# An expert feed-forward layer in a two-layer decoder: intermediate width 704 laid out as 768 with zeros

## The chip, the core and the metric

The kernel runs as one launch on one core of a Trainium2 chip. The time is the device time of the launch in microseconds (us). Before the change it is 1408.85 us, the median of three runs (1405.96 to 1409.43).

## What is computed

Eight sequences of 256 tokens of width 256 go through two post-norm decoder layers. Each layer has a self-attention, a cross-attention and a feed-forward block, and after each block `x = layernorm(x + block(x))`. The last block is the one that the change touches, an expert layer:

```python
def _L1_ffn_ref(inputs, w1, w3, w2):          # inputs (8, 256, 256)
    D_MODEL, D_FF, N_EXPERTS = 256, 704, 8
    B, T, D = inputs.shape
    E = w1.shape[0]
    C = T // E                                 # 32 tokens of each sequence per expert
    x = inputs.reshape(B, E, C, D)
    gate = jnp.einsum('becd,edf->becf', x, w1)
    up = jnp.einsum('becd,edf->becf', x, w3)
    h = jax.nn.silu(gate) * up
    out = jnp.einsum('becf,efd->becd', h, w2)
    return out.reshape(B, T, D)
...
x = _layernorm(x + _L1_ffn_ref(x, L1_ffn_w1, L1_ffn_w3, L1_ffn_w2), axis=-1)
```

All weights and activations of this block are float32.

## The kernel before, in words

Each engine walks a fixed list of stages, written out by hand in the strings `PE_ORDER`, `ACT_ORDER`, `DVE_ORDER` and `POOL_ORDER`. The engines meet through semaphores: `full[b]` and `drained[b]` for each of the eight PSUM banks, and single ones such as `moe_tanh` and `moe_gate`. Sequences follow each other, with the stages of neighbouring sequences interleaved. Behind them comes the expert layer. Its first experts lie between the last stages of sequence 7, and from about 1320 us on the experts are alone.

The expert layer is 16 runs, numbered 0 to 15 in `MOE_RUN`. A run is one expert with 128 tokens (32 of each of four sequences): experts 0 to 7 for the first four sequences, then 7 to 0 for the others. A run has these stages:

- `mx`: the 128 x 256 token tile is transposed on TensorE (line 1425) and copied to `xT` by ScalarE (line 958).
- `mg.0`, `mg.1`, `mg.2`: the six 128-wide slices of the intermediate width, two in a stage. For a slice, w1 and w3 are each applied in two matmuls (256 input rows, two at 128). The weights are the stationary operand and the 128 tokens stream. A stage is so eight matmuls, and in the trace each float32 matmul is two records, so 16 records. 704 is five slices of 128 and one of 64: the second slice of `mg.2` has 64 stationary columns. I call it the *gate tail* below.
- ScalarE takes tanh of half the gate (lines 968 and 969, or 971), and VectorE makes `silu(gate) * up` of it in two steps (lines 1218 to 1225, or 1229 and 1232). For `mg.0` and `mg.1` that is one ScalarE and two VectorE instructions of 128 x 256. For `mg.2` it is twice as many, of 128 x 128 and of 64 x 128.
- `md`: six matmuls (12 records) with the hidden slices stationary and w2 streaming, 256 columns. In the sixth only 64 rows are contracted, the *down tail*. VectorE then adds the residual and makes the statistics (lines 1236 to 1239), GpSimd the inverse deviation (849, 850), VectorE normalises (`mz`, line 1244), and SyncE stores the result.

All these matmuls go through the helper `product` and carry its line, 1273. The lists keep some distance: `mg` of run i+1 often stands between `mg.2` and `md` of run i.

Expert weights have three slots in `w_area`. SyncE loads an expert with four DMAs (`expert_weights`, lines 640 to 642): w1 and w3 (128 partitions, two rows of 704 floats each), the first 640 rows of w2, and its last 64 rows. There are 13 loads; runs 8 to 10 find their expert still in a slot. The load for run i+3 is issued once VectorE has emptied the bank of `md` of run i, and `mg.0` of the run waits for all of it (line 1435's stage, on `w_in`). SyncE also issues the token loads and the result stores, in one queue and in program order.

Of the kernel before, what the change touches and what calls it, by code (L numbers as in the profile page):

```python
# [9 lines left out]
ALU = mybir.AluOpType  # L10
ACT = mybir.ActivationFunctionType
AX = mybir.AxisListType

P = 128
# [11 lines left out]
E = 8  # L26
F = 704
FT = -(-F // P)
FR = F - (FT - 1) * P
TE = N // E  # L30
BIG = 3.0e38
MAGIC = 12582912.0
# [336 lines left out]
def decoder_kernel(nc, x_d, ctx_d, padm_d, subm_d, wqkv0_d, wout0_d, wq_d, bq_d, wk_d, bk_d, wv_d, bv_d,  # L369
# [3 lines left out]
    with ctx:  # L373
# [11 lines left out]
        wk = w_area[:, 10240:12288].rearrange("p (k n) -> p k n", k=KT)  # L385
        wv = w_area[:, 12288:14336].rearrange("p (k n) -> p k n", k=KT)
        wo = w_area[:, 14336:16384].rearrange("p (k n) -> p k n", k=HP)
        EW = 2 * KT * F + FT * D
        w1 = [w_area[:, i * EW:i * EW + KT * F].rearrange("p (k n) -> p k n", k=KT) for i in range(MOE_SLOTS)]
        w3 = [w_area[:, i * EW + KT * F:i * EW + 2 * KT * F].rearrange("p (k n) -> p k n", k=KT) for i in range(MOE_SLOTS)]  # L390
        w2 = [w_area[:, i * EW + 2 * KT * F:(i + 1) * EW].rearrange("p (k n) -> p k n", k=FT) for i in range(MOE_SLOTS)]
        wqkv1 = sb("wqkv1", [P, KT, 3 * D])
        wout1 = sb("wout1", [P, KT, D])
        wqy = sb("wqy", [P, KT, D])
# [214 lines left out]
        def slot_loads(i):  # L609

            return sum(MOE_SLOT[k] == MOE_SLOT[i] for k in MOE_LOADS if k <= i)

        def width(j):
            return P if j < FT - 1 else FR

        def tiles(part):

            return [2 * int(part), 2 * int(part) + 1]

        def halves(b):  # L620

            return b[:, :].rearrange("p (j s n) -> p j s n", j=2, s=2)
# [5 lines left out]
        def tok(i):  # L628

            return slice(i * P, (i + 1) * P)  # L630
# [4 lines left out]
        def expert_weights(sp, i):  # L635

            slot, e = MOE_SLOT[i], MOE_RUN[i][1]
            main = (FT - 1) * P
            for dst, src in ((w1[slot], w1_d), (w3[slot], w3_d)):
                sp.dma_start(dst, src[bass.ds(e, 1)].rearrange("o (k p) n -> p (o k) n", p=P)).then_inc(w_in[slot], 16)  # L640
            sp.dma_start(w2[slot][:, 0:FT - 1, :], w2_d[bass.ds(e, 1), 0:main].rearrange("o (k p) n -> p (o k) n", p=P)).then_inc(w_in[slot], 16)
            sp.dma_start(w2[slot][0:FR, FT - 1, :], w2_d[bass.ds(e, 1), main:F].rearrange("o p n -> p (o n)")).then_inc(w_in[slot], 16)

        def passed(eng):

# [217 lines left out]
        def _(act):  # L863

            def stages(order):
# [8 lines left out]
                for stage, n, pair in order:  # L874
# [84 lines left out]
                    if kind == "mg":  # L959

                        k = 3 * n + int(part)
                        if k > 1:
                            before = divmod(k - 2, 3)
                            emptied(act, before[0], kind, str(before[1]))
                        b, done = filled(act, n, kind, part)
                        gate = halves(b)[:, :, 0, :]
                        if part == "2":
                            nc.scalar.activation(sg[k % 2][:, 0, :], gate[:, 0, :], ACT.Tanh, scale=0.5)
                            nc.scalar.activation(sg[k % 2][0:FR, 1, :], gate[0:FR, 1, :], ACT.Tanh, scale=0.5).then_inc(moe_tanh, 1)
                        else:  # L970
                            nc.scalar.activation(sg[k % 2][:, :, :], gate, ACT.Tanh, scale=0.5).then_inc(moe_tanh, 1)
                    if stage == "tp":
                        copy_out(n, stage, "out", oTT[h][:, :, :], "p (k n) -> p k n", k=KT)

# [4 lines left out]
        def _(dve):  # L979
# [33 lines left out]
            def stages(order):  # L1013

                for stage, n, pair in order:
# [194 lines left out]
                    if kind == "mg":  # L1210

                        k = 3 * n + int(part)
                        b = bank[bank_of(n, kind, part)]
                        done = drained[bank_of(n, kind, part)]
                        gate, up = halves(b)[:, :, 0, :], halves(b)[:, :, 1, :]
                        dve.wait_ge(moe_tanh, k + 1)
                        if part == "2":
                            nc.vector.scalar_tensor_tensor(out=sg[k % 2][:, 0, :], in0=sg[k % 2][:, 0, :], scalar=1.0, in1=gate[:, 0, :],
                                                           op0=ALU.add, op1=ALU.mult)
                            nc.vector.scalar_tensor_tensor(out=sg[k % 2][0:FR, 1, :], in0=sg[k % 2][0:FR, 1, :], scalar=1.0, in1=gate[0:FR, 1, :],  # L1220
                                                           op0=ALU.add, op1=ALU.mult).then_inc(moe_gate, 1)
                            dve.wait_ge(moe_gate, k + 1)
                            nc.vector.scalar_tensor_tensor(out=hT[h][:, FT - 2, :], in0=sg[k % 2][:, 0, :], scalar=0.5, in1=up[:, 0, :],
                                                           op0=ALU.mult, op1=ALU.mult)
                            nc.vector.scalar_tensor_tensor(out=hT[h][0:FR, FT - 1, :], in0=sg[k % 2][0:FR, 1, :], scalar=0.5, in1=up[0:FR, 1, :],  # L1225
                                                           op0=ALU.mult, op1=ALU.mult).then_inc(done, 1)
                        else:
                            j = tiles(part)[0]
                            nc.vector.scalar_tensor_tensor(out=sg[k % 2][:, :, :], in0=sg[k % 2][:, :, :], scalar=1.0, in1=gate,
                                                           op0=ALU.add, op1=ALU.mult).then_inc(moe_gate, 1)  # L1230
                            dve.wait_ge(moe_gate, k + 1)
                            nc.vector.scalar_tensor_tensor(out=hT[h][:, j:j + 2, :], in0=sg[k % 2][:, :, :], scalar=0.5, in1=up,
                                                           op0=ALU.mult, op1=ALU.mult).then_inc(done, 1)
                    if stage == "md":
                        b, done = filled(dve, n, stage, "out")
                        nc.vector.tensor_tensor(xe[n % TOKEN_SLOTS], b[:, 0:D], xe[n % TOKEN_SLOTS], ALU.add).then_inc(done, 1)
# [20 lines left out]
        def _(pe):  # L1257
            mm, tr = nc.tensor.matmul, nc.tensor.transpose

            def stages(order):  # L1260
# [22 lines left out]
                for stage, n, pair in order:  # L1283
# [143 lines left out]
                    if kind == "mg":  # L1427

                        slot = MOE_SLOT[n]
                        if part == "0":  # L1430
                            pe.wait_ge(w_in[slot], 64 * slot_loads(n))
                        b, done = claim(pe, n, kind, part, [("mx", "out")] if part == "0" else [])
                        for c, j in enumerate(tiles(part)):
                            for s, wx in enumerate((w1[slot], w3[slot])):
                                out = halves(b)[0:width(j), c, s, :]
                                last = product(out, [(wx[:, kt, j * P:j * P + width(j)], xeT[h][:, kt, :]) for kt in range(KT)])
                        last.then_inc(done, 1)
                    if stage == "md":
                        slot = MOE_SLOT[n]
                        b, done = claim(pe, n, stage, "out", [("mg", str(p)) for p in range(3)])  # L1440
                        product(b[:, 0:D], [(hT[h][0:width(j), j, :], w2[slot][0:width(j), j, :]) for j in range(FT)]).then_inc(done, 1)
                    if stage == "tf":
                        pe.wait_ge(qn_ready, n + 1)
                        b, done = claim(pe, n, stage, "out")
# [151 lines left out]
```

## Time and profile before

| | |
|---|---|
| median of three runs | 1408.85 us |
| the profiled execution's own time | 1409.65 us |
| its span, first to last instruction | 1407.6 us |
| TensorE busy, share of the span | 94% |
| mean granted TensorE clock | 0.984 |

The profile is of one execution. Around its span lie 2.05 us (1409.65 - 1407.6) in which no instruction of the kernel runs. The durations of TensorE records overlap, since matmuls are pipelined and their ends are modelled: what one costs in a stream is the distance from its start to the next start, its *pitch*, not its duration. A merged row gives the start of its first record and the count, so a pitch is the distance between the starts of two rows divided by the count of the first. In the shape column, 128\*64 means 128 array rows by 64 array columns in use. A number in brackets behind a row is idle time of that engine just before it, and what ended it.

### The profile page before, as it was taken

To read this page: it belongs to the slowest core of one execution; us is meant where nothing else is said; L and a number is where in the kernel's file an instruction comes from. 1 tells how busy PE (TensorE), PEld (TensorE's weight loads), DVE (VectorE), ACT (ScalarE), POOL (GpSimd) and SP (SyncE) were. 2 spreads that over 40 slices of the span, in tenths; PEclk is the share of its full clock that TensorE was granted. 3 is DMA by queue.
4 is the path that set the end of the run, shared out by engine and by line. 5 is a ranking of instruction groups with operands and counts; after the bars stand their busy time and mean duration, and the time that the engine had idled before them with its cause. 6 is when DMAs were issued, how large, how long until landed. Compare 5 with 4: busy or idle time off the path is not lost.

```text
span 1407.6 us, 27354 instructions
## 1 busy us (share of the span) xinstructions
PE 1323.0 (94%) x10024; PEld 971.7 (69%) x10024; DVE 874.1 (62%) x2790; ACT 681.8 (48%) x2010; POOL 392.3 (28%) x548
## 2 busy tenths in 40 slices
PE   8899899998999999998999899988999899899897
PEld 6676676766776676757676676667675766787776
DVE  5646657685477747693677647683758455755443
ACT  3427426653574537571665447462756267226111
POOL 5434214232242225132333224222513231110000
PEclk9899999999999999999999999999999999999999
DMA  9100000000000000000000000000002021262172
GB/s 344 34 1 2 1 1 12 2 16 1 12 2 16 2 12 1 2 16 12 2 1 16 2 12 1 8 10 12 1 1 78 1 96 38 74 219 71 49 248 89
DMA packets 38933, 53.32 MB, mean 38 GB/s; under 512 B 4561, under 2 KB 29457, under 8 KB 38801
## 3 DMA queue, kind: packets, MB, share of 16 engines
q1 hardware_dynamic: 38800, 51.57, 11.1%
q8 instruction: 81, 1.33, 0.4%
q14 instruction: 52, 0.42, 0.1%
HBM read 47.37 MB, written 4.19 MB: 37 GB/s over the span
## 4 chain that ended last, share of the span: by engine, by line
PE 86%; DVE 7%; DMA 2%; issue 2%; ACT 2%; SPq 1%; POOL 0%; DVEq 0%; ACTq 0%; POOLq 0%
PE bank L1273 49%; PE bank L1388 11%; PE bank L1409 7%; PE bank L1348 5%; PE bank L1361 3%; PE bank L1371 2%; PE bank L1403 2%; PE bank L1267 2%; DMA r<-in_ctx 1%; PE bank L1490 1%; PE bank L1476 1%; DVE p_ring L1118 1%; SPq L663 1%; PE bank L1504 1%; DVE stats L1028 1%
## 5 line engine op out<-in xcount | busy, mean ns | idle before, releaser
L818 POOL TENSOR_SCALAR p_ring<-p_ring,rowinv 128x128 f32<-128x128 f32 (+1 forms) x256 | 202.7, 802 | 350.0 <-DVE rowinv L1130 349.8
L1273 PE MATMUL bank<-xT,w_area 128*128 128x256 f32 (+2 forms) x1536 | 291.7, 338 | 7.2 <-ACT xT L872 3.1
L1273 PEld LDWEIGHTS bank<-xT,w_area 128*128 128x128 f32 (+1 forms) x1536 | 232.3, 190 | 49.1 <-issue 27.5
L932 ACT ACTIVATE pt_area<-bank 128x512 f32<-128x512 f32 (+1 forms) x384 | 191.7, 557 | 136.7 <-PE bank L1388 136.1
L1388 PE MATMUL bank<-ident_s,p_ring 128*128 128x128 f32 x1408 | 193.7, 279 | 2.9 <-issue 2.0
L1388 PEld LDWEIGHTS bank<-ident_s,p_ring 128*128 128x128 f32 x1408 | 153.9, 141 | 47.8 <-issue 38.0
L1273 PE MATMUL bank<-w_area,o_area 128*128 128x256 f32 x704 | 162.0, 384 | 7.1 <-DVE o_area L1225 6.4
L1273 PEld LDWEIGHTS bank<-w_area,o_area 128*128 128x128 f32 x704 | 130.1, 190 | 32.3 <-issue 16.4
L917 ACT ACTIVATE p_ring<-p_ring,negmax 128x128 f32<-128x128 f32 (+1 forms) x256 | 112.8, 445 | 74.3 <-DVE negmax L1118 74.3
L1409 PE MATMUL bank<-pt_area,v_area 128*64 128x256 f32 (+1 forms) x1024 | 124.0, 366 | 3.2 <-ACT pt_area L932 3.1
L919 ACT ACTIVATE p_ring<-bank,negmax 128x256 f32<-128x256 f32 x256 | 117.9, 487 | 17.0 <-DVE negmax L1108 17.0
L921 ACT ACTIVATE p_ring<-p_ring,negmax 128x256 f32<-128x256 f32 x256 | 107.2, 501 | 29.9 <-DVE negmax L1118 29.9
L1108 DVE TENSOR_REDUCE negmax<-bank 128x2 f32<-128x512 f32 x128 | 82.4, 685 | 57.8 <-PE bank L1348 56.9
L872 ACT ACTIVATE v_area<-bank 128x512 f32<-128x512 f32 x72 | 43.2, 600 | 134.1 <-PE bank L1267 58.9
L1136 DVE TENSOR_SCALAR p_ring<-p_ring,rowinv 128x256 f32<-128x256 f32 x256 | 105.4, 453 | 4.0
L1118 DVE CUSTOM_DVE_ANT_0 p_ring<-bank,v_area 128x256 f32<-128x256 f32 x256 | 92.8, 419 | 15.0 <-PE bank L1371 10.5
L1409 PEld LDWEIGHTS bank<-pt_area,v_area 128*64 128x64 f32 x1024 | 63.5, 136 | 54.8 <-issue 35.4
L854 POOL TENSOR_SCALAR var_e<-mv 128x2 f32<-128x2 f32 x40 | 9.2, 230 | 321.2 <-DVE mv L1031 321.2
L809 POOL TENSOR_TENSOR qk_area<-o_area 128x256 f32<-128x256 f32 x64 | 46.8, 732 | 159.8 <-DVE o_area L1087 159.8
L1118 DVE CUSTOM_DVE_ANT_0 p_ring<-bank,mask 128x128 f32<-128x128 f32 (+1 forms) x256 | 75.3, 352 | 18.1 <-PE bank L1361 16.2
L1086 DVE TENSOR_TENSOR o_area<-bank,rope 128x512 f32<-128x512 f32 x64 | 44.0, 687 | 56.0 <-PE bank L1273 56.0
L1348 PE MATMUL bank<-qk_area 64*128 64x256 f32 x512 | 72.6, 402 | 0.0
(153 smaller groups left out, 1927.8 us busy)
## 6 DMA issues: line engine op xcount, KB each, us to landing
w_area<-in_w SPq DMA_DIRECT2D x26, 704.0 KB, 5.6
w_area<-in_w SPq DMA_DIRECT2D x13, 640.0 KB, 7.0
w_area<-in_wqkv SPq DMA_DIRECT2D x6, 512.0 KB, 6.5
x<-in_x SPq DMA_DIRECT2D x8, 256.0 KB, 2.7
r<-in_ctx SPq DMA_DIRECT2D x8, 256.0 KB, 2.8
x_by_expert<-xb SPq DMA_DIRECT2D x32, 64.0 KB, 1.7
out<-cT SPq DMA_DIRECT2D x64, 32.0 KB, 4.5
pad_i<-in_padm SPq DMA_DIRECT2D x8, 128.0 KB, 3.1
```

What stands on the lines that cost most here:

```text
L818: last = nc.gpsimd.tensor_scalar(p_ring[:, p, i, 0, 0:keys], p_ring[:, p, i, 0, 0:keys], rowinv[:, c, i, 0:1], None, ALU.mult)
L917: e = nc.scalar.activation(p[:, s, 0:keys], p[:, s, 0:keys], ACT.Exp, bias=bias, scale=-1.0, accum_out=total)
L919: e = nc.scalar.activation(p[:, s, :], bank[b][:, s * N:(s + 1) * N], ACT.Exp, bias=bias, accum_out=total)
L921: e = nc.scalar.activation(p[:, s, :], p[:, s, :], ACT.Exp, bias=bias, scale=-1.0)
L932: nc.scalar.activation(pt[:, slot, i, 0:cols], b[:, 0:cols], ACT.Copy).then_inc(done, 1)
L1108: nc.vector.tensor_reduce(least, two(b), AX.X, ALU.max, negate=True).then_inc(s_max, 1)
L1118: last = nc.vector.tensor_tensor_reduce(p[:, s, 0:keys], b[:, s * N:s * N + keys], mask, scale, BIG, ALU.add, ALU.min, least[:, s:s + 1])
L1136: last = nc.vector.tensor_scalar(p_ring[:, p, i, 1, :], p_ring[:, p, i, 1, :], rowinv[:, c, i, 1:2], None, ALU.mult)
L1273: last = mm(out, lhsT, rhs, start=(i == 0), stop=(i == len(pairs) - 1))
L1348: last = mm(b[:, qb * N:(qb + 1) * N], qkT[h][head, k, 0, tok(qb)], qkT[h][head, k, 1, :], start=True, stop=True)
L1388: last = tr(b[:, tok(col)], p_ring[:, slot, i, s, tok(kb)], ident[:, :])
L1409: last = mm(b[64 * s:64 * s + 64, q0:N], V[h][:, kb, (2 * k + s) * DH:(2 * k + s + 1) * DH], pt[:, slot, s, kb * N:kb * N + N - q0], start ...
```

## The change

The host hands w1 and w3 over as arrays of 768 columns and w2 as one of 768 rows, the last 64 zeros. On the chip every slice is a full one: the gate tail has 128 stationary columns, the down tail contracts 128 rows, and ScalarE and VectorE treat `mg.2` as they treat `mg.0` and `mg.1`. An expert is loaded with three DMAs, w1, w3 and w2 whole; `mg.0` waits for 48 instead of 64 counts for each load. A slot has 4608 instead of 4352 floats per partition. The stage lists are the same.

```diff
-FR = F - (FT - 1) * P
+FP = FT * P
...
-        EW = 2 * KT * F + FT * D
+        EW = 2 * KT * FP + FT * D
...
-            main = (FT - 1) * P
-            for dst, src in ((w1[slot], w1_d), (w3[slot], w3_d)):
+            for dst, src in ((w1[slot], w1_d), (w3[slot], w3_d), (w2[slot], w2_d)):
                 sp.dma_start(dst, src[bass.ds(e, 1)].rearrange("o (k p) n -> p (o k) n", p=P)).then_inc(w_in[slot], 16)
-            sp.dma_start(w2[slot][:, 0:FT - 1, :], w2_d[bass.ds(e, 1), 0:main].rearrange("o (k p) n -> p (o k) n", p=P)).then_inc(w_in[slot], 16)
-            sp.dma_start(w2[slot][0:FR, FT - 1, :], w2_d[bass.ds(e, 1), main:F].rearrange("o p n -> p (o n)")).then_inc(w_in[slot], 16)
...
-                        if part == "2":
-                            nc.scalar.activation(sg[k % 2][:, 0, :], gate[:, 0, :], ACT.Tanh, scale=0.5)
-                            nc.scalar.activation(sg[k % 2][0:FR, 1, :], gate[0:FR, 1, :], ACT.Tanh, scale=0.5).then_inc(moe_tanh, 1)
-                        else:
-                            nc.scalar.activation(sg[k % 2][:, :, :], gate, ACT.Tanh, scale=0.5).then_inc(moe_tanh, 1)
+                        nc.scalar.activation(sg[k % 2][:, :, :], gate, ACT.Tanh, scale=0.5).then_inc(moe_tanh, 1)
...
-                        if part == "2":
-                            nc.vector.scalar_tensor_tensor(out=sg[k % 2][:, 0, :], in0=sg[k % 2][:, 0, :], scalar=1.0, in1=gate[:, 0, :],
-                                                           op0=ALU.add, op1=ALU.mult)
-                            nc.vector.scalar_tensor_tensor(out=sg[k % 2][0:FR, 1, :], in0=sg[k % 2][0:FR, 1, :], scalar=1.0, in1=gate[0:FR, 1, :],
-                                                           op0=ALU.add, op1=ALU.mult).then_inc(moe_gate, 1)
-                            dve.wait_ge(moe_gate, k + 1)
-                            nc.vector.scalar_tensor_tensor(out=hT[h][:, FT - 2, :], in0=sg[k % 2][:, 0, :], scalar=0.5, in1=up[:, 0, :],
-                                                           op0=ALU.mult, op1=ALU.mult)
-                            nc.vector.scalar_tensor_tensor(out=hT[h][0:FR, FT - 1, :], in0=sg[k % 2][0:FR, 1, :], scalar=0.5, in1=up[0:FR, 1, :],
-                                                           op0=ALU.mult, op1=ALU.mult).then_inc(done, 1)
-                        else:
-                            j = tiles(part)[0]
-                            nc.vector.scalar_tensor_tensor(out=sg[k % 2][:, :, :], in0=sg[k % 2][:, :, :], scalar=1.0, in1=gate,
-                                                           op0=ALU.add, op1=ALU.mult).then_inc(moe_gate, 1)
-                            dve.wait_ge(moe_gate, k + 1)
-                            nc.vector.scalar_tensor_tensor(out=hT[h][:, j:j + 2, :], in0=sg[k % 2][:, :, :], scalar=0.5, in1=up,
-                                                           op0=ALU.mult, op1=ALU.mult).then_inc(done, 1)
+                        j = tiles(part)[0]
+                        nc.vector.scalar_tensor_tensor(out=sg[k % 2][:, :, :], in0=sg[k % 2][:, :, :], scalar=1.0, in1=gate,
+                                                       op0=ALU.add, op1=ALU.mult).then_inc(moe_gate, 1)
+                        dve.wait_ge(moe_gate, k + 1)
+                        nc.vector.scalar_tensor_tensor(out=hT[h][:, j:j + 2, :], in0=sg[k % 2][:, :, :], scalar=0.5, in1=up,
+                                                       op0=ALU.mult, op1=ALU.mult).then_inc(done, 1)
...
-                            pe.wait_ge(w_in[slot], 64 * slot_loads(n))
+                            pe.wait_ge(w_in[slot], 48 * slot_loads(n))
...
-                                out = halves(b)[0:width(j), c, s, :]
-                                last = product(out, [(wx[:, kt, j * P:j * P + width(j)], xeT[h][:, kt, :]) for kt in range(KT)])
+                                out = halves(b)[:, c, s, :]
+                                last = product(out, [(wx[:, kt, tok(j)], xeT[h][:, kt, :]) for kt in range(KT)])
...
-                        product(b[:, 0:D], [(hT[h][0:width(j), j, :], w2[slot][0:width(j), j, :]) for j in range(FT)]).then_inc(done, 1)
+                        product(b[:, 0:D], [(hT[h][:, j, :], w2[slot][:, j, :]) for j in range(FT)]).then_inc(done, 1)
...
-        "w1": arr("L1_ffn_w1"), "w3": arr("L1_ffn_w3"), "w2": arr("L1_ffn_w2"),
+        **{w: np.pad(arr(f"L1_ffn_{w}"), ((0, 0), (0, 0), (0, FP - F))) for w in ("w1", "w3")},
+        "w2": np.pad(arr("L1_ffn_w2"), ((0, 0), (0, FP - F), (0, 0))),
```

On TensorE the order of the instructions around runs 12 to 14 shows what stands there before. `w_area` is the weights, `xT` the transposed tokens, `o_area` the hidden slices; the shape is that of the output, so that the gate tails show as 64x128, while the down tails are hidden among the six 128x256 of each `md`.

```order
L1273 MATMUL bank<-w_area,o_area 128x256 x6
L1425 MATMUL bank<-ident_s,x 128x128 x2
L1425 MATMUL bank<-ident_s,r 128x128 x2
L1273 MATMUL bank<-xT,w_area 128x128 x20
L1273 MATMUL bank<-xT,w_area 64x128 x4
L1273 MATMUL bank<-xT,w_area 128x128 x16
L1273 MATMUL bank<-w_area,o_area 128x256 x6
```

The same place in the changed kernel:

```order
L1252 MATMUL bank<-w_area,o_area 128x256 x6
L1404 MATMUL bank<-ident_s,x 128x128 x2
L1404 MATMUL bank<-ident_s,r 128x128 x2
L1252 MATMUL bank<-xT,w_area 128x128 x40
L1252 MATMUL bank<-w_area,o_area 128x256 x6
```

The count of matmuls is the same, 40, and nothing has changed places; the four narrow ones have become full ones, and with them all 40 have one shape.

## Rows read from the trace of the kernel before

**Rows 1.** The page: busy time of each engine; shares of the chain that ended last.

```profile
PE 1323.0 (94%) x10024; PEld 971.7 (69%) x10024; DVE 874.1 (62%) x2790; ACT 681.8 (48%) x2010; POOL 392.3 (28%) x548
...
PE 86%; DVE 7%; DMA 2%; issue 2%; ACT 2%; SPq 1%; POOL 0%; DVEq 0%; ACTq 0%; POOLq 0%
```

**Rows 2.** The chain that ended last, from 1200 us: start us, us, what.

```profile
1224.13 0.44 DVE x L1236
...
1228.53 1.30 DVE qk_area L1187 x2
...
1285.58 0.43 DVE o_area L1232
...
1310.31 0.44 DVE r L1236
...
1318.27 2.05 DMA x<-x_by_expert
...
1339.96 17.38 PE bank L1273 x120
...
1387.10 0.28 ACT o_area L968
1387.38 0.15 ACT o_area L969
```

**Rows 3.** Timeline of PE, full shapes: start us, us, engine, line, what.

```profile
1245.74 3.74 PE L1273 MATMUL bank<-xT,w_area 128*128 128x128 f32 x32
1249.32 0.60 PE L1267 MATMUL bank<-ident_s,v_area 128*128 128x128 f32 x4
...
1266.58 1.89 PE L1273 MATMUL bank<-wvy,cT 128*128 128x256 f32 x8
1268.30 2.95 PE L1273 MATMUL bank<-w_area,o_area 128*128 128x256 f32 x12
```

**Rows 4.** Timeline of PE, md of run 13, mg.2 and mx after it.

```profile
1381.95 2.95 PE L1273 MATMUL bank<-w_area,o_area 128*128 128x256 f32 x12
1384.83 2.18 PE L1273 MATMUL bank<-xT,w_area 128*128 128x128 f32 x16
1386.93 0.44 PE L1425 MATMUL bank<-ident_s,r 128*128 128x128 f32 x2
```

**Rows 5.** Timeline of PEld (weight loads), same stretch.

```profile
1378.27 3.65 PEld L1273 LDWEIGHTS bank<-xT,w_area 128*128 128x128 f32 x32 [0.17 <-issue]
...
1384.20 0.29 PEld L1273 LDWEIGHTS bank<-w_area,o_area 64*128 64x128 f32 x2 [0.33 <-issue]
```

**Rows 6.** Weight loads by shape, 1203 to 1407 us: busy us, mean ns, idle before.

```profile
L1273 PEld LDWEIGHTS bank<-xT,w_area 128*128 128x128 f32 x640 | 76.2, 197 | 9.4 <-issue 8.9 <-DVE negmax L1118 0.4
...
L1273 PEld LDWEIGHTS bank<-xT,w_area 128*64 128x64 f32 x128 | 13.5, 136 | 1.9
```

**Rows 7.** Timeline of all engines, mg.1 and mg.2 of run 15, then md.

```profile
1394.83 0.38 ACT L971 ACTIVATE o_area<-bank 128x256 f32<-128x256 f32 x1 [4.38 <-PE bank L1273]
...
1395.70 0.42 DVE L1232 SCALAR_TENSOR_TENSOR o_area<-o_area,bank 128x256 f32<-128x256 f32 x1
...
1396.74 0.28 ACT L968 ACTIVATE o_area<-bank 128x128 f32<-128x128 f32 x1 [1.53 <-PE bank L1273]
...
1397.92 0.27 DVE L1225 SCALAR_TENSOR_TENSOR o_area<-o_area,bank 64x128 f32<-64x128 f32 x1
...
1398.35 3.02 PE L1273 MATMUL bank<-w_area,o_area 128*128 128x256 f32 x12 [1.70 <-DVE o_area L1225]
```

**Rows 8.** The load for run 12: issue, us to landing, and the stage that needs it.

```profile
1346.72 0.99 SPq L642 DMA_DIRECT2D w_area<-in_w  x1
...
w_area<-in_w SPq DMA_DIRECT2D x1, 64.0 KB, 7.2
...
1358.27 3.81 PE L1273 MATMUL bank<-xT,w_area 128*128 128x128 f32 x32 [0.57 <-ACT xT L958]
```

**Rows 9.** One stretch by windows: us, busy (x instructions) of PE to POOL, PEclk, DMA, GB/s.

```profile
1321.20:1324.60 3.40, 3.24 (x15) 3.27 (x16) 0.41 (x1) 0.02 (x1) 0.11 (x1) 0.50 0.08 17
```

More of the change, by code:

```diff
@@ L387, in decoder_kernel @@
         wo = w_area[:, 14336:16384].rearrange("p (k n) -> p k n", k=HP)
-        EW = 2 * KT * F + FT * D
-        w1 = [w_area[:, i * EW:i * EW + KT * F].rearrange("p (k n) -> p k n", k=KT) for i in range(MOE_SLOTS)]
-        w3 = [w_area[:, i * EW + KT * F:i * EW + 2 * KT * F].rearrange("p (k n) -> p k n", k=KT) for i in range(MOE_SLOTS)]
-        w2 = [w_area[:, i * EW + 2 * KT * F:(i + 1) * EW].rearrange("p (k n) -> p k n", k=FT) for i in range(MOE_SLOTS)]
+        EW = 2 * KT * FP + FT * D
+        w1 = [w_area[:, i * EW:i * EW + KT * FP].rearrange("p (k n) -> p k n", k=KT) for i in range(MOE_SLOTS)]
+        w3 = [w_area[:, i * EW + KT * FP:i * EW + 2 * KT * FP].rearrange("p (k n) -> p k n", k=KT) for i in range(MOE_SLOTS)]
+        w2 = [w_area[:, i * EW + 2 * KT * FP:(i + 1) * EW].rearrange("p (k n) -> p k n", k=FT) for i in range(MOE_SLOTS)]
         wqkv1 = sb("wqkv1", [P, KT, 3 * D])
@@ L611, in slot_loads @@
             return sum(MOE_SLOT[k] == MOE_SLOT[i] for k in MOE_LOADS if k <= i)
-        def width(j):
-            return P if j < FT - 1 else FR
         def tiles(part):
```

## The prediction

> **What bounds the kernel now.** I read the page first. TensorE is busy 94% of the span, and the chain that ended last lies on TensorE for 86% [rows 1]. A gain is then to be had only where the chain is on TensorE in the expert layer, from about 1200 us on. The chain from 1200 us shows these stretches: long pieces of line 1273, such as 120 records in one piece at 1339.96, and between them a few pieces on VectorE, ScalarE and a DMA [rows 2]. Before that it changes only the first weight loads, for which nobody waits.
>
> Then I read what a matmul costs in a stream, from the timeline. With the full array in use, 32 records of 128 streamed columns take 1249.32 - 1245.74 = 3.58 us, a pitch of 0.112 us, and eight of 256 columns take 1268.30 - 1266.58 = 1.72 us, a pitch of 0.216 [rows 3]. Now the stages with a tail. `md` of run 13 takes 1384.83 - 1381.95 = 2.88 us for 12 records [rows 4], where 12 x 0.216 = 2.59. `mg.2` behind it takes 1386.93 - 1384.83 = 2.10 for 16 records [rows 4], where 16 x 0.112 = 1.79. The same 16 record slots of `mg.0` are cheap: 32 of them from 1378.27 to 1381.95 take 3.68 [rows 4, 5], only 0.10 over 32 x 0.112.
>
> So a change of the array's shape costs time on both of its sides. The ten full records of `md` last from 1381.95 to 1384.20, 2.25 us against 2.16: 0.09 lost at the boundary. The tail's two last 0.63 against 0.43 [rows 4, 5]: another 0.09 at the boundary behind them, and 0.11 on the first. The 0.10 of `mg.0` above is the first record after a change (a gate tail stands ahead of it). The weight loads say why: before the down tail the loads are idle for 0.33 us, and 0.17 before the row at 1378.27 [rows 5]. In these two places the next weights are not fetched beside the running matmul. For the gate tail the rest of 2.10 after a start of 0.10, two boundaries of 0.09 and 1.79 is 0.03: its first record, with a shorter load.
>
> **The change part by part.** With all slices full, each run loses up to four shape changes. I call them G-in (into the gate tail, 0.09 + 0.03 = 0.12), G-out (0.09 + 0.10 = 0.19), D-in (into the down tail, 0.09 + 0.11 = 0.20) and D-out (0.19). An "out" is saved only if the next stage uses the full array; if it has another shape, it pays its own change anyway. A saving counts only if the chain is on TensorE there.
>
> - G-in counts in 14 of 16 runs: 14 x 0.12 = 1.68. Not in run 5, since at 1278 to 1286 the chain runs over VectorE's softmax and gate work [the piece at 1285.58, rows 2], and not in run 7, below.
> - G-out counts in runs 0, 1, 3, 4, 6, 10 and 13: 7 x 0.19 = 1.33. After run 2 and 5 another shape follows. In runs 8, 12 and 15 `md` waits for VectorE right behind `mg.2`, with at most a transpose between, and the wait takes the saving. In 9, 11 and 14 the next `mx` copy waits behind the two tanh on ScalarE: they hold the chain for 0.28 + 0.15 = 0.43 [rows 2], one tanh of 128 x 256 takes 0.38 [rows 7], so 3 x 0.05 = 0.15 there.
> - D-in counts in 14 runs: 14 x 0.20 = 2.80. Not in runs 1 and 7.
> - D-out counts in runs 2, 3, 5 and 8 to 14: 10 x 0.19 = 1.90. After run 4 another shape follows, and run 15 ends.
> - What is swallowed: from 1224.13 to 1230 the chain goes from `md` of run 0 over VectorE to the linear attention's masked queries (line 1187) [rows 2], so D-out of 0 and both of run 1 gain nothing. From 1310.31 it goes from `md` of run 6 over VectorE, the store of sequence 7 and the load of its tokens, which lands at 1320.3 [rows 2]; TensorE waits for it, so D-out of run 6 and all of run 7 gain nothing.
> - The chain behind `mg.2`, where TensorE waits for it: now from the tanh at 1396.74 to the end of the last product at 1397.92 + 0.27 = 1398.19, 1.45 us; for a full stage from 1394.83 to 1395.70 + 0.42 = 1396.12, 1.29 [rows 7]. That is 0.16 in runs 8, 12 and 15, 0.48. Elsewhere ScalarE and VectorE are saved time that nobody waits for.
> - About 0.05 us less for each of the four "out" behind which only transposes stand (run 6's G-out, D-out of 2, 5 and 12): a first record with shorter loads pays less, 0.03 for the gate tail, and I put theirs at 0.05, an estimate between the two: -0.2.
> - The wider gate tail: its weight loads take 197 instead of 136 ns [rows 6], 128 of them. In full stages these loads lie beside the matmul before, and the pitch of 0.112 has them in it already. I take 0 beyond the 0.03 above. If all of it showed it would be 128 x 0.061 = 7.8 us; the low end is 0.
> - The DMAs: per expert 2304 instead of 2112 KB, and one issue less. Of the late loads the one for run 12 has the least room: last issue at 1346.72, landed 7.2 us later at 1353.9, needed by `mg.0` of run 12 at 1358.27, which then waits for ScalarE and not for it [rows 8]. That is 4.4 us of room. The trace has no load of this shape. At the same rate the 9% are 0.65 of the 7.2 us; without the last issue of 0.99 us [rows 8] it may land 0.2 us earlier. Both ends are hidden. The room shrinks by the 0.5 us that a run saves.
> - The clock: granted at half from 1321.20 to 1324.60, after TensorE had waited for the tokens of run 8: 15 records in 3.4 us [rows 9] where 3.4 / 0.112 = 30 would fit, a loss of 15 x 0.112 = 1.7 us. The wait before it grows by what run 7 gains, so I keep it at the same price. Bounds: gone, -1.7, or once more, +1.7.
>
> Sum: 1.68 + 1.33 + 0.15 + 2.80 + 1.90 + 0.48 - 0.2 = 8.1 us, from the profiled 1409.65 to 1401.5. The median of the runs is 0.8 below the profiled one, which gives 1400.7. I say 1401.
>
> **The rivals.**
>
> *Nothing moves (no change).* The pitch goes by streamed columns alone and the gaps at the tails are an artefact of modelled ends, or another engine takes the place. For it: the number and length of matmuls is the same, and the engines behind them stay. Then only the 0.48 + 0.15 of the other engines come: 1408.85 - 0.6 = 1408.2. Against: starts of rows are measured, and the starts of four rows in a row leave no room [rows 4, 5]. The Trainium skill's "TensorE: Matmul & The Clock Gate", Step-by-step: what each phase is for, is on its side: throughput is purely the number of streamed columns, so a half-filled tail costs what a full one does. By that rule the tails would cost nothing now. The chance is 5%, since the rows speak against it.
>
> *The wider weight loads show (no change).* If the 128 loads of the gate tail lay open, 7.8 us would come back and 0.3 stay: 1408.5. Against: full stages already load 128 columns for every record at a pitch of 0.112 [rows 3]. The Trainium skill's "TensorE: Matmul & The Clock Gate", LDWEIGHTS (loading the stationary operand), has the load's time go by columns alone, 53 ns for 64 and 107 for 128, so twice the load; the trace agrees on the step, 136 to 197 ns. The chance is 4%.
>
> *The expert loads come late (slower).* From run 11 on each load has only the time between the end of `md` three runs back and `mg.0`. If the new rows (3072 bytes, and w2 in one DMA) moved so much more slowly that a load took over 4.4 us longer, TensorE would wait for it in each of runs 11 to 15, and since a late run also issues the next load late, nothing is made up. With a landing twice as late as now, 14.4 us behind the last issue, each is 14.4 - 7.2 - 4.4 = 2.8 us late: 5 x 2.8 = 14 less 8.1, 1408.85 + 5.9 = 1414.8; it decides from 6 us more per load on (4.4 of room, and 1.6 x 5 = 8). For it: nothing but that the shape is new. The chance is 2%.
>
> *Half of it is swallowed (faster by less).* Waits that are hidden now come out behind a quicker TensorE between 1200 and 1310 us, where attention stages stand between the experts and VectorE is in the chain already, and the clock drops once more. Then 0.8 + 1.7 + 0.8 of this stretch (runs 0 and 1, runs 2 to 4, runs 5 and 6) gives half, and 1.7 goes to the clock: 8.1 - 1.65 - 1.7 = 4.8, 1404. The chance is 15%.
>
> **How the numbers follow.** The forecast has 74%, the rivals 5, 4, 2 and 15. The forecast's own upper side: all changes saved wherever the full shape follows, 16 x (0.12 + 0.20) + 14 x 0.19 + 14 x 0.19 = 10.4, and the clock's 1.7 as well, gives 1408.85 - 12.1 = 1396.7. The runs shown scatter by 3 us below the median and 1 above, so I take 1396.5 to 1405 for 8 in 10, which holds the fourth rival and leaves out the first three. A change under 0.3%, 4.2 us, cannot be told from none here. Faster than that: 74% and most of the 15, 86%. Same: the first two rivals and the rest, 11%. Slower: 3%.
>
> **What would show it.** Right, if in the new profile no 128\*64 or 64\*128 rows with `w_area` are left, `md` takes 2.59 to 2.6 us from start to next start and `mg.2` 1.79, the idle of weight loads before `md`'s last two records is gone, and the alone part (from the tokens' landing on, 87 us now) is shorter by 4.9 us. Wrong in the first two rivals, if `md` or `mg.2` keep 2.88 or 2.10 with full shapes, or the pitch of 0.112 grows. Wrong in the third, if `mg.0` waits for a DMA into `w_area`. For the swallowed part I look whether the chain still crosses VectorE at `md` of run 0 and the token load of run 8, and whether TensorE's waits there have grown by 0.4 to 0.7 us each.

## The result and the profile after

The changed kernel takes 1398.6 us, the median of five runs (1396.43 to 1400.58); the kernel before, beside it, 1408.85 (1405.96 to 1412.09). The ratio is 0.9932, 95% interval 0.991 to 0.9954: faster by 9.6 us, with 6.5 to 12.7 as the interval. 1401 was forecast, 1396.5 to 1405 as the range. The profiled execution takes 1396.43 us, its span 1394.6; the span of before was 1407.6, so 13.0 us are to be found.

The page, first busy time and then the chain that ended last, answers to [rows 1]:

```profile
PE 1309.2 (94%) x10024; PEld 970.6 (70%) x10024; DVE 872.0 (63%) x2758; ACT 680.4 (49%) x1994; POOL 392.1 (28%) x548
...
PE 86%; DVE 7%; DMA 2%; issue 2%; ACT 2%; SPq 1%; POOL 0%; DVEq 0%; POOLq 0%; ACTq 0%
```

The count on PE is the same and its busy time is 13.8 us less; VectorE's and ScalarE's lists lose 32 and 16 instructions and hardly any time. The shares of the chain stay.

The timeline of PE at the place of [rows 4]: `md` of run 13, `mg.2` and `mx` behind it, `mg.1` and `md` of run 14.

```profile
1370.45 2.76 PE L1252 MATMUL bank<-w_area,o_area 128*128 128x256 f32 x12
1373.04 1.95 PE L1252 MATMUL bank<-xT,w_area 128*128 128x128 f32 x16
1374.83 0.38 PE L1404 MATMUL bank<-ident_s,r 128*128 128x128 f32 x2
1375.89 2.02 PE L1252 MATMUL bank<-xT,w_area 128*128 128x128 f32 x16 [0.68 <-ACT xT L952]
```

`md` takes 1373.04 - 1370.45 = 2.59 us, where it took 2.88, and `mg.2` 1374.83 - 1373.04 = 1.79, where it took 2.10. These are 12 x 0.216 and 16 x 0.112: nothing but the pitch is left. The weight loads of the same stretch run through, with no idle ahead of or inside `md`, where [rows 5] have 0.17 and 0.33:

```profile
1364.87 5.55 PEld L1252 LDWEIGHTS bank<-xT,w_area 128*128 128x128 f32 x49
1370.34 2.46 PEld L1252 LDWEIGHTS bank<-w_area,o_area 128*128 128x128 f32 x12
1372.83 1.97 PEld L1252 LDWEIGHTS bank<-xT,w_area 128*128 128x128 f32 x16
```

The weight loads by shape in the expert layer (busy us, mean ns), to [rows 6]: all 768 are of one shape and take 192 ns, where the full ones took 197 and the narrow ones 136. In the pitch of `mg.2` the wider loads do not show.

```profile
L1252 PEld LDWEIGHTS bank<-xT,w_area 128*128 128x128 f32 x768 | 88.4, 192 | 7.0 <-issue 6.1 <-DVE negmax L1108 0.4
```

What TensorE waited for in the expert layer (us in total, times, longest), first before and then after. These views show where a gain turned into a wait:

```profile
PE bank L1273 <- DVE o_area L1225: 6.4, 4, 1.7
PE bank L1273 <- ACT xT L958: 2.8, 6, 0.6
...
PE bank L1425 <- DMA x<-x_by_expert: 1.5, 1, 1.5
PE bank L1476 <- DVE qk_area L1187: 1.1, 1, 1.1
```

```profile
PE bank L1252 <- DVE o_area L1211: 5.9, 4, 1.5
PE bank L1252 <- ACT xT L952: 3.1, 6, 0.7
...
PE bank L1404 <- DMA x<-x_by_expert: 2.1, 1, 2.1
PE bank L1455 <- DVE qk_area L1177: 1.5, 1, 1.5
```

The waits for the linear attention's queries and for the tokens of run 8 have grown by 0.4 and 0.6, what was forecast as swallowed. The chain still crosses VectorE and the token load there, as in [rows 2] (start us, us, what):

```profile
1220.35 0.44 DVE x L1215
...
1224.75 1.30 DVE qk_area L1177 x2
...
1303.90 0.44 DVE r L1215
...
1311.84 1.97 DMA x<-x_by_expert
```

The load for run 12, to [rows 8]: its three issues start at 1336.18 and take 1.42 us together, and the stage that needs it starts at 1348.11, behind ScalarE. The 5.8 us to landing are the median of the three; the last one, issued at 1337.13, lands 7.6 us later at 1344.8, so 3.4 us of room are left of 4.4. From the first issue to the last landing the load takes 8.6 us, as before. In no place does TensorE wait for `w_area`.

```profile
1336.18 1.42 SPq L636 DMA_DIRECT2D w_area<-in_w  x3
...
w_area<-in_w SPq DMA_DIRECT2D x3, 768.0 KB, 5.8
...
1348.11 3.81 PE L1252 MATMUL bank<-xT,w_area 128*128 128x128 f32 x32 [0.68 <-ACT xT L952]
```

What differs from the forecast is the clock. The stretch of 3.4 us behind the tokens' landing, granted at half before (1.2 of 2.4 GHz) [rows 9], is at full speed here, with 30 records instead of 15 (us, busy and count of PE to POOL, PEclk, DMA, GB/s):

```profile
1314.87:1318.27 3.40, 3.40 (x30) 3.40 (x31) 0.84 (x2) 0.38 (x1) 0.00 (x0) 1.00 0.18 43
```

Before, a second such stretch stood at 1201.70, behind transposes that had waited 2.45 us for VectorE; it is gone as well (before first, then after):

```profile
1201.70:1205.10 3.40, 3.40 (x19) 3.13 (x18) 3.08 (x11) 0.77 (x2) 0.00 (x0) 0.50 0.00 0
...
1200.20:1203.60 3.40, 3.40 (x32) 3.24 (x31) 3.08 (x11) 1.14 (x3) 0.00 (x0) 1.00 0.00 0
```

To place the 13.0 us I cut both traces at three starts of PE records: the transposes behind the last long wait ahead of the experts (line 1448 before, 1427 after), `mx` of run 8, and `md` of run 15. The first two, before and then after:

```profile
1200.48 0.40 PE L1448 MATMUL bank<-identb,v_area 128*128 128x128 bf16 x4 [2.45 <-DVE v_area L1167]
1320.36 0.44 PE L1425 MATMUL bank<-ident_s,x 128*128 128x128 f32 x2 [1.47 <-DMA x<-x_by_expert]
...
1199.03 0.40 PE L1427 MATMUL bank<-identb,v_area 128*128 128x128 bf16 x4 [2.44 <-DVE v_area L1157]
1313.86 0.44 PE L1404 MATMUL bank<-ident_s,x 128*128 128x128 f32 x2 [2.06 <-DMA x<-x_by_expert]
```

| us | before | after | less by |
|---|---|---|---|
| span's start to the transposes | 1200.48 | 1199.03 | 1.45 |
| A: to `mx` of run 8 | 119.88, one half-clock stretch | 114.82, none | 5.06 |
| B: to `md` of run 15 | 77.99, one | 71.76, none | 6.23 |
| to the span's end | 9.23 | 9.03 | 0.20 |

The first row ends ahead of every changed instruction but the first weight loads. Whether the rest is shapes or clock, the experiments had to show, and they give A and B as well.

### The profile page after: what moved, and what is told of

It reads as the page before. It is cut to its first block, busy times and chain, and to the rows that moved or that the text cites. A ratio compares the mean times of both kernels' runs of the same rounds, so it can differ in the third digit from the quotient of the medians.

```text
span 1394.6 us, 27293 instructions
## 1 busy us (share of the span) xinstructions
PE 1309.2 (94%) x10024; PEld 970.6 (70%) x10024; DVE 872.0 (63%) x2758; ACT 680.4 (49%) x1994; POOL 392.1 (28%) x548
## 2 busy tenths in 40 slices
DMA packets 39556, 55.88 MB, mean 40 GB/s; under 512 B 4352, under 2 KB 30080, under 8 KB 39424
## 4 chain that ended last, share of the span: by engine, by line
PE 86%; DVE 7%; DMA 2%; issue 2%; ACT 2%; SPq 1%; POOL 0%; DVEq 0%; POOLq 0%; ACTq 0%
PE bank L1252 49%; PE bank L1367 11%; PE bank L1388 7%; PE bank L1327 5%; PE bank L1340 3%; PE bank L1350 2%; PE bank L1246 2%; PE bank L1382 2%; DMA r<-in_ctx 1%; PE bank L1469 1%; PE bank L1455 1%; DVE p_ring L1108 1%; SPq L657 1%; PE bank L1483 1%; DVE stats L1018 1%
## 5 line engine op out<-in xcount | busy, mean ns | idle before, releaser
L1252 PE MATMUL bank<-xT,w_area 128*128 128x256 f32 (+1 forms) x1536 | 285.3, 334 | 7.4 <-ACT xT L866 3.9
L1252 PEld LDWEIGHTS bank<-xT,w_area 128*128 128x128 f32 x1536 | 230.6, 192 | 44.4 <-issue 24.6
L1252 PE MATMUL bank<-w_area,o_area 128*128 128x256 f32 x704 | 158.7, 381 | 6.6 <-DVE o_area L1211 5.9
```

The costliest lines, as they stand in the source:

```text
L1252: last = mm(out, lhsT, rhs, start=(i == 0), stop=(i == len(pairs) - 1))
```

## The experiments

My theory was that of the prediction: each change of the array's shape costs on both of its sides, and the rest is hidden. Its rivals were that columns alone count and the gain came from somewhere else (the clock, the loads, fewer instructions on ScalarE and VectorE, the order of the matmuls), or that the wider tail costs a part of what the shapes save. The first four ran on one chip (the kernel before: 1410.96 us median), the next four on one (1410.31), the last two on one (1409.54). Each ratio is to the kernel before beside it.

**The down tail alone** (`width(j)` is 64 for the last slice, 128 for the others).

```diff
-product(b[:, 0:D], [(hT[h][:, j, :], w2[slot][:, j, :]) for j in range(FT)])
+product(b[:, 0:D], [(hT[h][0:width(j), j, :], w2[slot][0:width(j), j, :]) for j in range(FT)])
```

> The changed kernel, but the sixth matmul of md contracts 64 rows again; nothing else differs. Theory (a change of the array's shape costs on both sides): md goes from 2.59 back to 2.88 us, the weight loads show an idle of 0.3 us before the last two records of md again, and the stage behind md starts with a slower record; 14 x 0.20 + 10 x 0.19 - 0.15 = 4.5 us more than the changed kernel, about 1403 us. Rival (columns alone set the time, and the gain came from the clock, the loads and the shorter chains on ScalarE and VectorE): md stays at 2.59 and the time at that of the changed kernel, 1398.6.

Measured: 1404.18 us, ratio 0.996 (0.9946 to 0.9973). The timeline, PE first and then the weight loads, at `md` of run 13:

```profile
1375.41 2.95 PE L1255 MATMUL bank<-w_area,o_area 128*128 128x256 f32 x12
1378.29 2.05 PE L1255 MATMUL bank<-xT,w_area 128*128 128x128 f32 x16
1380.18 0.38 PE L1407 MATMUL bank<-ident_s,r 128*128 128x128 f32 x2
```

```profile
1377.66 0.29 PEld L1255 LDWEIGHTS bank<-w_area,o_area 64*128 64x128 f32 x2 [0.33 <-issue]
1378.29 1.86 PEld L1255 LDWEIGHTS bank<-xT,w_area 128*128 128x128 f32 x16 [0.33 <-issue]
```

`md` is back at 2.88, and the loads are idle on both sides of the tail. The stage behind takes 1380.18 - 1378.29 = 1.89 instead of 1.79, its first record 0.10 longer. The columns streamed are those of the changed kernel to the last one, so the first rival falls. The interval of the time overlaps that of the changed kernel (0.991 to 0.9954), so it is the length of `md`, and A and B in the table below, that decide.

**The gate tail alone.**

```diff
-out = halves(b)[:, c, s, :]
-last = product(out, [(wx[:, kt, tok(j)], xeT[h][:, kt, :]) for kt in range(KT)])
+out = halves(b)[0:width(j), c, s, :]
+last = product(out, [(wx[:, kt, j * P:j * P + width(j)], xeT[h][:, kt, :]) for kt in range(KT)])
```

> The changed kernel, but the matmuls of the second slice of mg.2 use 64 stationary columns again; ScalarE and VectorE still treat the whole slice, and what they find in the other 64 rows of the bank is left over from earlier work and meets the zero rows of w2. Theory (shape changes): mg.2 goes from 1.78 to 2.10 us, md stays at 2.59; 14 x 0.12 + 7 x 0.19 - 0.05 = 3.0 us more than the changed kernel, about 1401.5. Rival (the wider weight loads of the full gate tail show in part): this kernel is faster than the changed one, by up to 7.8 us. Rival (columns alone): no difference.

Measured: 1404.94 us, ratio 0.9955 (0.9938 to 0.9972). `mg.2` of run 14 takes 1380.01 - 1378.01 = 2.00 us behind a full `md`; with the 0.10 that a first record costs behind a down tail this is the 2.10 of before. The expected 2.10 left that out:

```profile
1375.41 2.76 PE L1255 MATMUL bank<-w_area,o_area 128*128 128x256 f32 x12
1378.01 2.07 PE L1255 MATMUL bank<-xT,w_area 128*128 128x128 f32 x16
1380.01 0.44 PE L1407 MATMUL bank<-ident_s,r 128*128 128x128 f32 x2
```

The rival of the wide loads wanted a kernel faster than the changed one, with a shorter `mg.2`; `mg.2` is longer by 0.2 us, so it falls. The times alone do not tell the two kernels apart (their intervals overlap); A and B below do.

**The instructions on ScalarE and VectorE alone.** `mg.2`, and no other stage, in pieces of 128 x 128 and 64 x 128, the first lines:

```diff
-nc.scalar.activation(sg[k % 2][:, :, :], gate, ACT.Tanh, scale=0.5).then_inc(moe_tanh, 1)
+nc.scalar.activation(sg[k % 2][:, 0, :], gate[:, 0, :], ACT.Tanh, scale=0.5)
+nc.scalar.activation(sg[k % 2][0:FR, 1, :], gate[0:FR, 1, :], ACT.Tanh, scale=0.5).then_inc(moe_tanh, 1)
...
```

> The changed kernel, but ScalarE and VectorE treat mg.2 in twice as many instructions, of 128 x 128 and 64 x 128, as before the change; all matmuls stay full. Theory: only the chain behind mg.2 where TensorE waits for it grows, 3 x 0.16 (runs 8, 12, 15) and 3 x 0.05 (runs 9, 11, 14): 0.6 us more than the changed kernel, about 1399.2, and md and mg.2 stay at 2.59 and 1.78. Rival (the change gained because the other engines have half the instructions in mg.2): most of the 10 us come back, 1405 or more.

Measured: 1402.73 us, ratio 0.9935 (0.9912 to 0.9957), not to be told from the changed kernel. `md` of run 15 waits for VectorE for 1.70 us, as before [rows 7]; in the changed kernel it was 1.53:

```profile
1394.63 1.75 PE L1268 MATMUL bank<-w_area,o_area 128*128 128x256 f32 x7 [1.70 <-DVE o_area L1220]
```

So 0.17 where 0.16 was put. From `md` to `md`, the steps behind run 8 are longer by 0.04, 0, 0.04, 0.16, 0, 0.04 and 0.16 us, 0.44 together. Run 8's own step holds a half-clock stretch of 6.8 us and a slow store (below), so its part is read from the wait ahead of its `md`: 1.48 us, and 1.32 in the changed kernel. That makes 0.6. The rival would have wanted most of the 10 us.

**More changes of shape, the same matmuls.** The kernel before with the loops of `mg` exchanged:

```diff
-for c, j in enumerate(tiles(part)):
-    for s, wx in enumerate((w1[slot], w3[slot])):
+for s, wx in enumerate((w1[slot], w3[slot])):
+    for c, j in enumerate(tiles(part)):
```

> The kernel before, but in mg.2 the two loops are exchanged, so that w1 on the full slice, w1 on the tail, w3 on the full slice and w3 on the tail follow each other: the same matmuls, with one more change into the gate tail and one more out of it in each run. Theory (the price stands at the boundary): mg.2 goes from 2.10 to 2.10 + 0.12 + 0.19 = 2.41 us, and 14 x 0.31 = 4.3 us more than the kernel before, about 1413. Rival (a narrow record is slow by itself, or columns alone): mg.2 stays at 2.10 and the time at 1408.85.

Measured: 1415.88 us, ratio 1.0038 (1.0023 to 1.0052), 5.4 us more. `mg.2` and `mx` of run 15, PE and then the loads:

```profile
1392.56 2.51 PE L1273 MATMUL bank<-xT,w_area 128*128 128x128 f32 x16
1395.01 0.44 PE L1425 MATMUL bank<-ident_s,r 128*128 128x128 f32 x2
```

```profile
1392.56 1.05 PEld L1273 LDWEIGHTS bank<-xT,w_area 128*128 128x128 f32 x8 [0.33 <-issue]
1393.79 1.05 PEld L1273 LDWEIGHTS bank<-xT,w_area 128*128 128x128 f32 x8 [0.17 <-issue]
1395.01 0.20 PEld L1425 LDWEIGHTS bank<-ident_s,r 128*128 128x128 f32 x2 [0.17 <-issue]
```

2.45 us instead of 2.10 (a row here merges four full and four narrow loads; its idle is that of the return to full). One change in and one out cost 0.34 to 0.35, where 0.31 was put, and the steps from `md` to `md` without a further half-clock stretch are 0.34 longer: 14 x 0.34 = 4.8, 16 x 0.34 = 5.4. The price stands at the boundary, not on narrow records.

**The same exchange with full tiles**, in the changed kernel: the control for the last one.

```diff
-for c, j in enumerate(tiles(part)):
-    for s, wx in enumerate((w1[slot], w3[slot])):
+for s, wx in enumerate((w1[slot], w3[slot])):
+    for c, j in enumerate(tiles(part)):
```

> The changed kernel with the same exchange of the two loops, in all three stages of mg. Every tile is full, so there is no change of shape, and only the order of the same matmuls differs. Theory: mg.2 stays at 1.78 us, no difference to the changed kernel. Rival (what the exchange cost with a narrow tail was the order itself, with another weight block at each step): mg.2 grows by 0.3 us as it would with the tail, 4 us more.

Measured: 1399.37 us, ratio 0.9923 (0.9903 to 0.9942), and A and B are those of the changed kernel (table below). The order alone costs nothing that these runs can show.

**Four loads per expert** (TensorE then waits for 64 counts again).

```diff
-for dst, src in ((w1[slot], w1_d), (w3[slot], w3_d), (w2[slot], w2_d)):
+for dst, src in ((w1[slot], w1_d), (w3[slot], w3_d)):
...
+sp.dma_start(w2[slot][:, 0:FT - 1, :], w2_d[bass.ds(e, 1), 0:main].rearrange(...)).then_inc(w_in[slot], 16)
+sp.dma_start(w2[slot][:, FT - 1, :], w2_d[bass.ds(e, 1), main:FP].rearrange(...)).then_inc(w_in[slot], 16)
```

> The changed kernel with w2 of an expert in two loads, 640 and 128 rows, so four loads per expert instead of three. Theory (loads are hidden): no difference to the changed kernel; the weights land about 1 us later and still ahead of the mg.0 that needs them. Rival (a part of the gain is the shorter issue of three loads on SyncE, which lets result stores and token loads go earlier): 1 to 3 us more than the changed kernel.

Measured: 1400.57 us, ratio 0.993 (0.9912 to 0.9948). No difference, and B is 71.75 where the first trace of the changed kernel has 71.76: the loads are hidden, three or four. The load for run 12 takes 8.8 us from first issue to last landing instead of 8.6; 1 us more was expected.

**The changed kernel again**, without an edit, for the clock.

> The changed kernel itself once more, for its scatter beside the clock. If the half-clock stretch near 1321 us of the kernel before is bound to the wait for the tokens of run 8, it should be there here too, and the time about 1400 us where it is; if it comes and goes from execution to execution, the profiled span is about 1.7 us longer with it than without, at the same lengths of md (2.59 us) and mg.2 (1.78).

Measured: 1401.38 us, ratio 0.9934 (0.9916 to 0.9952). Both half-clock stretches are there, the one behind the tokens with 15 records as in [rows 9]:

```profile
1317.10:1320.50 3.40, 3.29 (x15) 3.32 (x16) 0.00 (x0) 0.00 (x0) 0.00 (x0) 0.50 0.15 34
```

The table of A and B, with the half-clock stretches in each (one of 6.8 us is counted as two):

| us | A | half clock | B | half clock |
|---|---|---|---|---|
| before | 119.88 | 1 | 77.99 | 1 |
| changed, first trace | 114.82 | 0 | 71.76 | 0 |
| changed, again | 116.45 | 1 | 73.33 | 1 |
| down tail narrow | 118.01 | 1 | 74.45 | 0 |
| gate tail narrow | 118.21 | 1 | 73.24 | 0 |
| ScalarE, VectorE split | 118.09 | 1 | 74.92 | 2 |
| tails alternating | 123.70 | 1 | 83.76 | 3 |
| full, alternating | 116.40 | 1 | 73.33 | 1 |
| four loads | 114.93 | 0 | 71.75 | 0 |

Two executions of the changed kernel differ by 1.63 in A and 1.57 in B. The way to `md` of run 0 and the step to `md` of run 8 hold a stretch each; the other steps from `md` to `md` differ by at most 0.01 us. So this is the price of a stretch, and whether it is there changes from one execution to the next. Traces of the changed kernel with equal stretches agree within 0.05 us in A and B; of the kernel before there is one. Compared at equal stretches, the change gives 119.88 - 116.45 = 3.43 in A and 77.99 - 73.33 = 4.66 in B, 8.09 us; with the 0.2 that run 15 saves behind B, 8.3.

The parts add up to it. The down tail costs 1.56 in A, 2.69 in B and 0.2 behind it, 4.4 (4.5 expected); the gate tail 1.76 and 1.48, 3.2 (3.0 expected); with the 0.6 of ScalarE and VectorE this is 8.2. In two traces A holds something else too: the store of sequence 7's tokens, on the chain ahead of run 8, took 1.74 us in the repeated kernel, but 3.46 with the split (first row) and 3.17 with the alternating tails (second):

```profile
1314.16 3.46 DMA x_by_expert<-xb
```

```profile
1317.66 3.17 DMA x_by_expert<-xb
```

In the other ten traces it takes 1.72 to 1.74. Whether these 1.4 to 1.7 us are chance, no run shows, since each of the two kernels has one trace; without them the A of the split kernel, 116.4, is that of the changed one. In its B the long half-clock stretch counts for less than two, since it begins 0.8 us ahead, in the wait for the tokens.

**Filling the waits.** The waits for VectorE ahead of `md` of runs 8 and 12 had taken part of the gain, so I moved ready stages in front of them.

```diff
-... mg.2.8@2 mx.9@7 md.8@6 mg.0.9@4 ... mg.2.12@3 md.12@0 mx.13@1 mx.14@7 mg.0.13@5 ...
+... mg.2.8@2 mx.9@7 mg.0.9@4 md.8@6 ... mg.2.12@3 mx.13@1 mx.14@7 md.12@0 mg.0.13@5 ...
```

> The changed kernel, but on TensorE two stages are moved in front of a md that waits for VectorE: mg.0 of run 9 ahead of md of run 8, and mx of runs 13 and 14 ahead of md of run 12. Theory (the time goes where TensorE waits in the expert layer): the waits of 1.6 and 1.8 us ahead of these two md are filled with 3.6 and 0.9 us of matmuls that are ready, so about 1.5 + 1.0 = 2.5 us less than the changed kernel, near 1396. Rival (the wait turns up again later, since VectorE gets the bank of md 3.6 us later and with it the next weights and the next stages): no difference, or up to 2 us more.

Measured: 1399.15 us, ratio 0.9922 (0.9904 to 0.994). The trace has one half-clock stretch in each part, A 116.30 and B 71.73: 1.6 less in B than the changed kernel with the same stretches, not 2.5. The times alone do not tell the two apart. The expectation was wrong in both places:

```profile
1326.78 0.38 PE L1404 MATMUL bank<-ident_s,x 128*128 128x128 f32 x2
1327.84 2.02 PE L1252 MATMUL bank<-xT,w_area 128*128 128x128 f32 x16 [0.68 <-ACT xT L952]
...
1362.32 0.44 PE L1404 MATMUL bank<-ident_s,r 128*128 128x128 f32 x2
1363.68 2.61 PE L1252 MATMUL bank<-w_area,o_area 128*128 128x256 f32 x11 [0.93 <-DVE o_area L1211]
```

`mg.0` of run 9 was not ready: it waits for the copy of the transposes just ahead of it, and in the other place two transposes are too little to fill the wait.

**Filling them in full**, with the copies a stage earlier and the last wait filled too; TensorE's list is shown, those of ScalarE and VectorE are changed to match:

```diff
-... mg.1.8@1 mg.2.8@2 mx.9@7 md.8@6 mg.0.9@4 ... md.11@4 mg.2.12@3 md.12@0 mx.13@1 mx.14@7 mg.0.13@5 ... md.14@2 mg.1.15@6 mg.2.15@4 md.15@3
+... mg.1.8@1 mx.9@7 mg.2.8@2 mg.0.9@4 md.8@6 ... md.11@4 mx.13@1 mg.2.12@3 mg.0.13@5 md.12@0 mx.14@7 ... mg.1.15@6 mg.2.15@4 md.14@2 md.15@3
```

> The changed kernel with the waits of TensorE behind mg.2 filled more fully than before: the transposes mx of runs 9 and 13 a stage earlier, so that their copies lie beside mg.2; mg.0 of runs 9 and 13 ahead of md of runs 8 and 12; md of run 14 behind mg.2 of run 15; ScalarE's and VectorE's lists to match. Theory: the waits ahead of md of runs 8, 12 and 15 (1.6 + 1.8 + 1.8 us) go, as do those for the copies of runs 9 and 13 (some 0.5 and 0.6 beyond what the first filling saved), less some 0.5 at the end, where the last two md end on VectorE one after the other: 5 to 5.5 us less than the changed kernel, near 1395.5. Rival (VectorE or the weights are late in turn): the gain stays at the 1.6 us of the first filling or below.

Measured: 1396.85 us, ratio 0.9899 (0.9879 to 0.9919). Beside it on the same chip the changed kernel a third time:

> The changed kernel itself, beside the run above on the same chip: 0.993 of the kernel before, with none, one or two half-clock stretches between 1199 us and the last md, and 186.6 us from the first to the second of these places without one, 1.6 more for each.

Measured: 1402.42 us, ratio 0.9938 (0.9917 to 0.996), A and B 116.41 and 73.33 with one stretch each, 189.74 together, where 186.6 + 2 x 1.6 = 189.8 was expected. So the reordering takes another 5.6 us off, 0.9899 against 0.9938, with intervals that just touch. At the same mean clock of 0.984, five runs of the filled kernel take 1395.57 to 1397.26, and five of the changed one 1401.89 to 1402.68. Run 12 now:

```profile
1353.16 0.38 PE L1404 MATMUL bank<-ident_s,x 128*128 128x128 f32 x2
1353.38 3.74 PE L1252 MATMUL bank<-xT,w_area 128*128 128x128 f32 x32
1356.95 2.76 PE L1252 MATMUL bank<-w_area,o_area 128*128 128x256 f32 x12
1359.54 0.38 PE L1404 MATMUL bank<-ident_s,r 128*128 128x128 f32 x2
```

None of these rows has a wait any more, and `mg.2` of run 12, `mg.0` of run 13 and `md` of run 12 follow each other at the pitch. Like the first trace of the changed kernel, this one has no half-clock stretch between the transposes ahead of the experts and the last `md`; from those transposes to the span's end it takes 190.2 us against 195.6, 5.4 less. The filled kernel is faster than the changed one and the one before.

## Why the prediction was right, point by point

- **Changes of shape cost on both sides: right.** `md` and `mg.2` went to 2.59 and 1.79, and each comes back when its tail does. The Trainium skill's "TensorE: Matmul & The Clock Gate", Step-by-step: what each phase is for, has throughput go by streamed columns alone, which was the first rival. The kernel with the down tail alone streams the same columns and pays 0.29 us more per `md`, so the measurement decides against the rule at such a boundary. The Trainium skill's "TensorEngine Tiling (Array Packing)", Key Properties, says that changing the tiling mode drains TensorE; it gives no price. The idle of the weight loads, 0.33 us on both sides of the down tail and 0.17 behind the gate tail, agrees with a stop there. That a matmul of 64 rows or 64 columns is such a change of mode, and why the loads do not run ahead across it, no run shows.
- **The terms: right within 0.3.** G-in and G-out together were put at 3.0 and measured 3.2; one pair is 0.34, not 0.31. The small term in it was mis-sized: the first record of the gate tail costs 0.05 and not 0.03, since the narrow records behind it follow at 0.109 us and not at the 0.112 that was subtracted. D-in and D-out were put at 4.7, or 4.5 with the transposes, and measured 4.4.
- **The swallowed parts: right.** A was to gain 0.8 + 1.7 + 0.8 = 3.3 and gained 3.43 at equal clock; B and the end were to gain 4.9 and gained 4.66 + 0.2. The two waits grew as forecast.
- **The chain behind `mg.2`: right.** 0.48 was put for runs 8, 12 and 15; with the instructions split their waits are 1.48, 1.70 and 1.70 us, where the changed kernel has 1.32, 1.53 and 1.53, so 0.50. The fall of the waits from 6.4 to 5.9 us does not show it by itself: it comes from runs 7, 12 and 15, and in run 8 the saved boundary behind `mg.2` went into the wait (it is 1.16 us with the gate tail narrow).
- **The wider weight loads and the DMAs at nothing: right**, by the narrow gate tail and the four loads. The room of the load for run 12 shrank by 1.0 us, to 3.4, where 0.5 was put, and it was still enough.
- **The clock: the term that was off in the profiled run.** "Kept at the same price" holds for the second and third series' traces, with 1.6 where 1.7 was put, but in the first trace it was gone, and with it a stretch at 1201 us that the sum did not name: 3.2 us. The wait for the tokens, from which the term was argued, does not bring the stretch by itself: it grew from 1.5 to 2.1 us as forecast, and the clock behind it stayed full. Two of the five runs that were timed first had the mean clock 0.984, which in the traces of the repeated kernel goes with both stretches, and took 1400.51 and 1400.58; the three at 0.987 took 1396.43 to 1398.6. So the median fell on the better side by chance, 2.4 us under the forecast. The repeated series have 1401.38 and 1402.42.

So the 13.0 us of the two profiled spans are 8.3 of shapes, waits and the shorter chain, 3.2 of clock and 1.45 ahead of the changed stages, where nine other traces of the changed kernel and its variants, all alike up to there, lie between 1198.9 and 1202.4.

Open is why the half-clock stretches are there in one execution and not in the next. Ahead of the first one TensorE waits for VectorE for 2.45 us in the trace of before and of the repeated kernel, where the half clock follows, and for 2.44 in the first trace of the changed kernel and 2.45 in those of the four loads and the filled kernel, where it does not.

## What to carry to other kernels

A float32 tile that uses half of the array (64 rows or 64 columns here) did not take half the time, and not even the same time: an entry and an exit cost 0.34 to 0.39 us together beside records of 0.11 to 0.22 us, so pad to full tiles where the streamed columns stay the same, and where padding is not to be had, put the narrow tiles next to each other. Multiply such a price only by the places where the chain is on that engine, and look where the next wait takes it. Compare two traces at equal clock stretches before putting a difference down to the edit, and a wait is filled only by a stage whose own input is ready.

## What was not expected of the hardware

- The half-clock stretch of 3.4 us comes and goes in executions of the same kernel, at the same places, and costs 1.57 to 1.63 us each. The three traces of the changed kernel and that with four loads had it at both places or at neither; those with one narrow tail had it at the first alone.
- A change of the array's shape costs about the same whether rows or columns are halved: 0.09 us in the boundary, 0.10 in the first full record of 128 columns behind it, and 0.05 where that record is a transpose.
- The DMA that stores sequence 7's tokens takes 1.7 us in ten traces and 3.2 and 3.5 in the two others.
